# Adding the last stage's result into the output by an accumulating transfer

**Trace summary.** One profiled execution on the slowest core, in us unless ns is written; L12 is line 12 of the kernel. 1 busy time (PEld: TensorE's weight loads), 2 busy tenths in 40 slices (PEclk: granted clock), 3 DMA queues, 4 the chain that ended last, 5 costly groups with the idle time before them and its releaser, 6 DMA issues. The chain is left out here.

```text
span 2547.7 us, 51110 instructions
## 1 busy us (share of the span) xinstructions
PE 2148.2 (84%) x19173; PEld 963.6 (38%) x19174; DVE 1892.8 (74%) x2516; ACT 1468.7 (58%) x2047; POOL 644.2 (25%) x753
## 2 busy tenths in 40 slices
PE   3888756899999999999999999999886599999920
PEld 2444421222222222222222222222343599989810
DVE  7776524788889989999999999998775444444465
ACT  1344322567677777777777777888664233333344
POOL 4000012115535234232220000000045233333222
PEclk9899876889999999999999999999987799999965
DMA  2022234342433412411130000002144511111161
GB/s 87 17 84 84 79 90 78 56 102 93 133 105 105 100 62 88 115 64 62 50 79 29 29 17 28 2 29 70 53 171 134 221 50 50 46 48 48 39 215 66
DMA packets 104045, 195.89 MB, mean 77 GB/s; under 512 B 11892, under 2 KB 71796, under 8 KB 101680
## 3 DMA queue, kind: packets, MB, share of 16 engines
q1 hardware_dynamic: 79392, 99.50, 14.5%
q0 software_dynamic: 24464, 93.78, 10.7%
HBM read 91.48 MB, written 101.44 MB: 76 GB/s over the span
## 5 line engine op out<-in xcount | busy, mean ns | idle before, releaser
L1046 ACT ACTIVATE raw<-a_R 128x1024 f32<-128x1024 f32 (+3 forms) x1152 | 1089.7, 953 | 401.6 <-PE a_R L1301 374.4
L1109 DVE TENSOR_REDUCE a_mx<-a_R 128x2 f32<-128x1024 f32 (+1 forms) x1024 | 1188.0, 1204 | 147.7 <-PE a_R L1317 59.3
L1346 PE MATMUL a_O<-raw 128*17 128x256 f32 (+4 forms) x8960 | 697.0, 384 | 26.7 <-ACT raw L1046 17.9
L1317 PE MATMUL a_R<-raw,a_Q 48*128 48x512 f16 (+3 forms) x2304 | 438.1, 377 | 89.4 <-DVE a_mx L1109 25.7
L1301 PE MATMUL a_R<-a_Q,raw 49*128 49x512 f16 (+3 forms) x2304 | 440.6, 379 | 23.1 <-DVE a_mx L1109 15.9
L950 POOL TENSOR_SCALAR_AFFINE_SELECT raw<-raw 128x256 f32<-128x256 f32 x256 | 103.9, 406 | 1034.5 <-ACT raw L1046 1032.6
L1301 PEld LDWEIGHTS a_R<-a_Q,raw 49*128 49x128 f16 x2304 | 111.5, 93 | 495.0 <-issue 240.8
L1535 ACT ACTIVATE e_g<-e_H,k_tri 128x256 f32<-128x256 f32 x312 | 130.5, 470 | 264.6 <-PE e_H L1587 264.6
L1346 PEld LDWEIGHTS a_O<-raw 128*17 128x17 f32 x8960 | 152.1, 96 | 290.6 <-issue 227.8
L1317 PEld LDWEIGHTS a_R<-raw,a_Q 48*128 48x128 f16 x2304 | 111.9, 94 | 281.7 <-ACT raw L1046 160.7
L1587 PE MATMUL e_H<-e_xT,raw 128*128 128x256 f16 x1872 | 211.7, 273 | 0.0
(11 more groups left out here) (222 smaller groups left out, 1683.4 us busy)
## 6 DMA issues: line engine op xcount, KB each, us to landing
places_d<-k_h POOLq DMA_DIRECT2D x45, 780.0 KB, 6.8
k_h<-in_w POOLq DMA_DIRECT2D x16, 1024.0 KB, 6.2
wt_d<-a_parts POOLq DMA_DIRECT2D x16, 1024.0 KB, 4.5
raw<-wt_d SPq DMA_DIRECT2D x16, 1024.0 KB, 15.4
e_x<-places_d SPq DMA_DIRECT2D x39, 260.0 KB, 2.8
qk_d<-f_parts SPq DMA_DIRECT2D x8, 1024.0 KB, 5.4
a_Q<-qk_d SPq DMA_DIRECT2D x48, 128.0 KB, 5.0
raw<-qk_d SPq DMA_DIRECT2D x48, 128.0 KB, 9.6
```

Source lines behind the costliest of these rows:

```text
L1046: act.activation(Pt[:, n % P_SLOTS, :, c0:], R[:, 2 * slot:2 * slot + 2, c0:], ACT.Exp, scale=HD ** -0.5 / (QK_SCALE * QK_SCALE)).then_inc ...
L1109: dve.tensor_reduce(row.rearrange("p (b a t) -> p b a t", b=2, a=2)[:, :, pr, t], R[:, 2 * slot:2 * slot + 2, 0:width], AX.X, ALU.max).the ...
L1317: mm = pe.matmul(R[:, 2 * slot + b, at:at + width], queries(q)[rows, pair, t * P:(t + 1) * P], Kt[rows, pair, kk * CHUNK:kk * CHUNK + widt ...
L1346: mm = pe.matmul(O[h * VW:h * VW + HD + 1, cols], V[:, kk * TPC + j, g * GROUP + h, :], Pt[:, (2 * step + h // 2) % P_SLOTS, h % 2, cols], ...
```

**Old kernel.**

| what | us |
|---|---|
| median of three runs | 2548.63 (2547.74 to 2549.18) |
| the profiled execution's own time | 2549.45 |
| its span in the trace | 2547.7 |
| VectorE's last stage begins (eps memset) | 2440.39 |
| window 2440 to 2548: VectorE, ScalarE, GpSimd busy | 71.35, 54.62, 25.76 |
| window 2440 to 2484: share of the DMA engines, GB/s | 0.91, 293 |
| window 2484 to 2530: share of the DMA engines, GB/s | 0.23, 77 |
| store of one 512 KB chunk of the output, issue to landing, median | 2.9 |
| load of one 512 KB chunk of x1, issue to landing, median | 9.3 |

**Computes.**

```python
x = x + _layernorm(_L0_attn_ref(_layernorm(x)))   # conv, gates, scan, projection; the sum is x1
x = x + _layernorm(_L0_ffn_ref(_layernorm(x)))    # attention, then a mixture of 8 experts, top 2
...
# the end of _L0_ffn_ref
moe = jnp.einsum('ebsd,bse->bsd', y, w)
return layernorm(h + moe, g2, b2)
```

**Patch.** The front stage stores x1 directly into the output tensor. The final stage no longer loads x1; GpSimd's add and SyncE's store are replaced by one transfer for each chunk, issued by GpSimd, that adds the SBUF tile into the output in DRAM. GpSimd waits for all eight of them at its end. The front's parameter is still named x1_d and now receives `out`.

```diff
@@ final_phase
-        x1 = m.sb("x1", [P, TILES, D])
...
-                ge(sp, loaded[c % 2], 16 * (c // 2))
-                sp.dma_start(tiles_of(x1, c), rows_of(x1_d, c)).then_inc(loaded[c % 2], 16)
-
-            def store(c, b):
-                sp.wait_ge(s["res"], c + 1)
-                sp.dma_start(rows_of(out, c), tiles_of(x1, c)).then_inc(s["sent"], 16)
-            chunks((store, 0))
-            sp.wait_ge(s["sent"], 16 * CHUNKS)
...
             def result(c, b):
                 pool.wait_ge(s["r"], TPC * c + TPC)
-                pool.tensor_tensor(tiles_of(x1, c), tiles_of(ya, c), tiles_of(x1, c), ALU.add)\
-                    .then_inc(s["res"], 1)
-            for b in range(2):
-                pool.wait_ge(loaded[b], 16 * CHUNKS // 2)
+                pool.dma_start(rows_of(out, c), tiles_of(ya, c), accum_op=ALU.add).then_inc(queued["results"], 16)
             chunks((result, 0))
+            pool.wait_ge(queued["results"], 16 * CHUNKS)
...
@@ block_stack_kernel
-    x1_d, u2_d = (dram(n, [S, D]) for n in ("x1_d", "u2_d"))
+    u2_d = dram("u2_d", [S, D])
...
         front_phase(nc, spent, queued, ident, x, gate_w, gate_b, cand_w, cand_b, log_decay, out_wT, out_b, norm_w, w_qkv,
-                    x1_d, u2_d, qk_d, v_d)
+                    out, u2_d, qk_d, v_d)
```

More of the change, by code:

```diff
@@ L1609, in expert_phase, with final_phase @@
         body.close()
-def final_phase(nc, root, queued, ys_d, h, x1_d, weight, g2, b2, out):
+def final_phase(nc, root, queued, ys_d, h, weight, g2, b2, out):
     with ExitStack() as ctx:
@@ L1632, in final_phase @@
         s = {n: m.sem(n) for n in (
-            "consts in0 in1 gb0 gb1 eps m1 m2 nm1 q1 sd1 r1 g f nm2 q2 sd2 r2 shift r res sent").split()}
+            "consts gb0 gb1 eps m1 m2 nm1 q1 sd1 r1 g f nm2 q2 sd2 r2 shift r").split()}
         first = (queued["ga0"], queued["ga1"])
         second = (s["gb0"], s["gb1"])
-        loaded = (s["in0"], s["in1"])
         body = ctx.enter_context(ExitStack())
@@ L1786, in block_stack_kernel @@
         queued = {n: m.sem(n) for n in (
-            "consts w_a w_b wt_a wt_b places_a places_b sent y_out0 y_out1 ga0 ga1").split()}
+            "results consts w_a w_b wt_a wt_b places_a places_b sent y_out0 y_out1 ga0 ga1").split()}
         passed = ctx.enter_context(ExitStack())
@@ L1809, in block_stack_kernel @@
             expert_phase(nc, root, queued, ident, rt, W, places_d, bb1, bb2, expert_of, expert_f, row_of, ys_d)
-        final_phase(nc, root, queued, ys_d, h, x1_d, weight, g2, b2, out)
+        final_phase(nc, root, queued, ys_d, h, weight, g2, b2, out)
         m.clear()
```

**After the run.** New time over old: 0.9939, so faster.

The changed kernel takes 2531.88 us (median of seven runs, 2529.53 to 2539.91) against 2548.34 us for the kernel before (median of seven runs, 2546.52 to 2550.66). The ratio is 0.9939, with a 95% interval of 0.9927 to 0.9950: 16.5 us less, 0.6%. The profiled execution took 2531.88 us, its span in the trace is 2530.1 us.

The account below looks back on a forecast made before the run. VectorE sets the final stage's pace, lengthened by GpSimd's adds. ScalarE's end at 2515, plus 6 us transfer and 7.1 us drain, gives 2528 against 2539.5, a gain of 11.5 us: 2537 us predicted, range 2531 to 2543.

Parts of the forecast that it names:

- GpSimd's adds held VectorE up: Final stage: each add costs VectorE about 2.1 us; removing seven brings ScalarE's last pass forward by 14.5 us.
- while three adds ran: Final stage: VectorE's four passes of line 1724 took 5.84 us beside three adds, 1.64 us without an add.
- The x1 loads: Start of the final stage: dropping these 4 MB may give VectorE's first wait another 0.5 us.
- The accumulating transfer: Final stage's tail: estimated 6 us, from a plain load's 7.2 us; chunks about 7 us apart, so no pile-up.
- its way to a slower kernel: Final stage: transfers take 14 us each, eight queue from 2471, kernel about 2599 us; chance of slower 0.10.
- the drain: End of the final stage: GpSimd's closing drain follows the last accumulating transfer's landing and takes 7.1 us.

**Why the prediction was right, and which step of it failed.**

**The main cause: GpSimd's adds held VectorE up.** The prediction said that seven of the eight adds that GpSimd ran in the final stage each cost VectorE 2.08 us, 14.5 us in all. It held: ScalarE's last pass ended 75.07 us after the final stage's start, before it was 89.59 us, a difference of 14.5 us. With only the add left out of the kernel before, and every transfer kept (its output lacks x1), the same stretch took 75.4 us; with an add of each chunk put back beside the accumulating transfers it took 94.5 us and the kernel 2552.71 us, slower than before the change. It is VectorE's instructions that stretched while the adds ran, from 1.65 us for four to 3.73 us, and the profile counts that as VectorE's busy time. ScalarE's instructions kept their lengths (16.5 us for its 32 last steps before and after).

The prediction read the price from four instructions that took 5.84 us "while three adds ran". Those four hold only two adds' worth (5.84 against 1.67 us, 2.1 us each); the third add fell on the instruction behind them. Its line, then a single add and the instruction that it fell on, all in the kernel before:

```profile
2486.57 2.55 DVE L1731 SCALAR_TENSOR_TENSOR l_a<-l_yb,k_weight,l_ya 128x256 f32<-128x256 f32 x1
...
2516.99 2.34 POOL L1681 TENSOR_TENSOR l_x<-l_ya,l_x 128x1024 f32<-128x1024 f32 x1 [6.59 <-ACT l_ya L1712]
...
2517.12 2.50 DVE L1750 SCALAR_TENSOR_TENSOR l_f<-l_g,l_rstd,l_rows 128x256 f32<-128x256 f32 x1 [2.55 <-ACT l_ya L1712]
```

An instruction of this shape takes 0.48 us without an add beside it. So each add costs one stretch of about 2.1 us, as the prediction had it.

The page "SBUF — State Buffer" of the Trainium skill (section "SBUF: two separate sides") says that VectorE and GpSimd share one pair of ports under an exclusive lock: a VectorE instruction with two SBUF inputs and a GpSimd instruction that reads SBUF block one another for a whole instruction. The trace agrees: one 2.34 us add cost a VectorE instruction of 0.48 us, with two inputs in SBUF, about 2.0 us (2.50 us long).

**The x1 loads.** The prediction gave the removal of the x1 loads from the stage 0.5 us. It was worth nothing: VectorE's one wait for a load was 7.8 us before and 7.9 us after, though the loads of the first expert result landed faster (5.8 us, not 7.2).

**The accumulating transfer.** The prediction estimated it at 6 us from issue to landing, from a load's 7.2 us. The eight took 5.7 to 6.3 us, the last one 6.3 us. They came about 7 us apart, as it said, but for the last two, 2.6 us apart, which overlapped and cost little by it; a queue of transfers of 14 us each, its way to a slower kernel, did not arise. With the adding taken out of the transfer (the output lacks x1) it landed in 3.4 us, and the stretch from ScalarE's end to the drain's was 2.8 us shorter, in one execution: the adding costs that once, at the tail. The page "Collectives: The Full Stack" (section "The bandwidth ceiling: the fold count and why AG ≠ RS ≠ AR") of the Trainium skill says of a collective's ReduceScatter that it is slower than a plain copy because its add needs two source reads, not because the add costs cycles. That would fit the trace (6.1 against 3.4 us), but no run here separates the two.

**The step that failed: the drain.** The prediction took GpSimd's closing drain, the instruction that ends its part of the stage, as 7.1 us behind the last transfer's landing, as it had been behind the last add, and so forecast 13.1 us from ScalarE's end to the drain's. It was 8.2 us, since the drain took 1.54 us. On the trace the drain was to end at 2528.1 and ended at 2522.1: the drain itself was 5.6 us shorter, ScalarE ended 1.1 us earlier, and the transfer with the gap before it took 0.6 us more. So that term is the main reason why 2531.9 us came out and not 2537. The result lies 0.9 us inside the range's lower end of 2531, less than its own seven executions scatter (2529.53 to 2539.91): that the range held is in part luck. The idea that the drain runs behind all else was sound: with GpSimd waiting for the last store in the kernel before, the drain still took 7.09 us behind that wait and ended 3.1 us later after the stage's start. Wrong was that its length is fixed. It was 7.1 us in the four kernels in which GpSimd issued eight transfers in the final stage and 1.5 to 1.6 us in the four in which it issued sixteen, whether the second eight were accumulating, plain stores or loads. That GpSimd waits for all its own loads first did not shorten it (7.1 us). The cause stays open: in every one of these runs SyncE also issued the x1 loads where the drain was long and didn't where it was short, so that the length goes by GpSimd's number of transfers is argued, not shown.

**What is left.** The profiled spans differ by 17.6 us: 14.5 from VectorE, 1.3 at the tail, 0.2 behind the stage, and 1.6 us ahead of the stage, which lies within what traces with the same code ahead of it differ by (2.5 us in one group, 4.6 us in the other). The tail's 1.3 us are a balance: the last add and a drain of 7.1 us went, and a gap of 0.3 us, a transfer of 6.3 us and a drain of 1.54 us came.

**What the new tail still costs.** With the add left out and SyncE storing plainly the kernel took 2527.86 us, 4 us less than the changed one: its last store landed 3.2 us after ScalarE's end, where the accumulating transfer and the drain behind it took 8.2 us. Its output lacks x1, so it is no form of the change; whether a kernel with the full output can end as early was not tried.

**What to carry to other kernels.**

When a GpSimd instruction that reads SBUF runs beside a VectorE that sets the pace, compare VectorE's instructions of one shape with and without it beside them; the difference times the number of overlaps is the gain of taking it away, and the idle time of GpSimd says nothing on it. An accumulating transfer can take the place of a load, an add and a store where its queue keeps up with the chunks (here 6.1 us for each, one about every 7 us); what it costs is its longer landing, once, behind the last chunk. The closing drain of GpSimd counts only if it ends last, and its length is to be measured in the kernel at hand, not carried over from another form of it.

**What the runs showed of the hardware that was not expected.**

- GpSimd's closing drain took 7.1 us behind eight transfers of its own in the stage (four kernels) and about 1.54 us behind sixteen (four kernels). Where the row holds the drain alone, it was 7094 ns in two kernels, and 1541 ns in three. SyncE issued 24 transfers of chunks in the first four kernels and 8 or 16 in the others, so which number it goes by is open.
- An add of 128x1024 behind a transfer's issue on GpSimd cost VectorE 3.2 us (19.4 us for six, up to 3.3 us each); behind nothing it cost 2.1 us. An issue with no add behind it cost VectorE nothing (1.65 against 1.64 us for four instructions).
- Even a VectorE instruction of 128x4 stretched from 0.16 to 2.12 us beside an add, in the kernel before. With the x1 loads issued by GpSimd, one of 128x4 that reads a single tile stretched too, from 0.17 to 2.18 us.

Two lines of timelines show the last point, the first from the kernel before, the second from the kernel in which GpSimd issues the x1 loads:

```profile
2525.76 2.12 DVE L1760 TENSOR_TENSOR l_shift<-l_nm,l_rstd 128x4 f32<-128x4 f32 x1
```

```profile
2486.71 2.18 DVE L1754 TENSOR_SCALAR l_nm<-l_sums 128x4 f32<-128x4 f32 x1
```
